# Zero multiplications on TensorE around three stretches of an eight-stage transformer kernel

### What does this kernel compute?

```python
def _L2_attn_ref(x, wq, wk, wv, wo):          # 16 heads of 8, blocks of 64 tokens
    q, k, v = (proj(wq), proj(wk), proj(wv))
    block_scores = jnp.einsum('bhid,bhjd->bhij', q_mean, k_mean) / np.sqrt(D)
    block_mask = block_scores > THRESH
    ...
    attn = softmax(where(full_mask, q @ k.T * SCALE, -inf))
    smask = block_max > THRESH
    attn = jnp.where(sfull, attn, 0.0)
    ...

def _L2_ffn_ref(x, W1, b1, W2, b2):
    def _quantize(W):
        gamma = jnp.mean(jnp.abs(W))
        return jnp.clip(jnp.round(W / (gamma + EPS)), -1.0, 1.0)
    h = jax.nn.relu(jnp.einsum('bsd,fd->bsf', x, _quantize(W1)) + b1)
    return jnp.einsum('bsf,df->bsd', h, _quantize(W2)) + b2

x = x + _L2_attn_ref(_layernorm(x), ...)
x = x + _L2_ffn_ref(_layernorm(x), ...)
x = x + _L3_attn_ref(_layernorm(x), ...)      # rotary, causal, 16 heads of 8
x = x + _L3_ffn_ref(_layernorm(x), ...)       # 8 experts, top 2
```

### Which lines change?

Two more zero products stand at the end of each `layer_norm` with transposes. In the ternary MLP 6 are put ahead of the sum of the weights and 14 ahead of the first products. In the rotated preparation 14 are put between the two halves of the values and 12 behind the second; in the blocked preparation 36 at the end of TensorE's program.

```diff
@@ layer_norm, after the transposes @@
-                hold_clock(pe, c, c.bank(7), 4)
+                hold_clock(pe, c, c.bank(7), 6)
@@ ternary_mlp, block.tensor @@
+            hold_clock(pe, c, c.bank(6), 6)
             pe.wait_ge(step, 3)
             pe.matmul(c.bank(7)[:, 0:2], ones[:, :], sums[:, :], start=True, stop=True).then_inc(sums_ps_ready, 1)
...
+            hold_clock(pe, c, c.bank(6), 14)
             pe.wait_ge(step, 8)
             for g in range(CHUNKS):
                 pe.wait_ge(x_high, g + 1)
@@ rotated_prepare, block.tensor @@
             project(1)
             project(2)
             values(0)
+            hold_clock(pe, c, c.bank(7), 14)
             values(1)
+            hold_clock(pe, c, c.bank(0), 12)
@@ blocked_prepare, block.tensor @@
                 if g % 2:
                     block_masks(g // 2)
             spread_masks(0)
+            hold_clock(pe, c, c.bank(0), 36)
```

### What does the profiler show before the change?

One profiled execution on the slowest core, in us unless ns is written; L12 is line 12 of the kernel. 1 busy time (PEld: TensorE's weight loads), 2 busy tenths in 40 slices (PEclk: granted clock), 3 DMA queues, 4 the chain that ended last, 5 costly groups with the idle time before them and its releaser, 6 DMA issues. The chain is left out here.

```text
span 925.4 us, 18428 instructions; the slowest of 8 cores (910.0 to 925.4 us)
## 1 busy us (share of the span) xinstructions
PE 750.2 (81%) x7376; PEld 444.2 (48%) x7376; DVE 617.2 (67%) x1276; ACT 478.5 (52%) x879; POOL 110.3 (12%) x164
## 2 busy tenths in 40 slices
PE   5866687899999986999752689899997977957868
PEld 2734334555555543788630234444443545621447
DVE  5889564666666656998755898877782147248638
ACT  5355244566666632322370499887888612132543
POOL 0000000011111100421020010201102003000004
PEclk9867988799999997999975599999999997566999
DMA  2000200000000004000148000000000011036000
GB/s 68 1 1 0 65 1 1 1 1 1 1 1 2 1 1 147 1 1 1 62 99 208 1 1 2 2 2 2 3 2 2 3 40 56 20 116 192 2 2 7
DMA packets 21010, 25.97 MB, mean 28 GB/s; under 512 B 3243, under 2 KB 16573, under 8 KB 20798
## 3 DMA queue, kind: packets, MB, share of 16 engines
q1 hardware_dynamic: 20926, 24.79, 9.4%
HBM read 18.76 MB, written 5.24 MB: 26 GB/s over the span
## 5 line engine op out<-in xcount | busy, mean ns | idle before, releaser
L2884 DVE TENSOR_REDUCE blm_tops<-psum 128x16 f32<-128x1024 f32 x128 | 150.3, 1216 | 31.1 <-PE psum L2575 30.7
L2734 ACT ACTIVATE blm_e<-psum 128x512 f32<-128x512 f32 x256 | 136.2, 618 | 6.6 <-PE psum L2599 4.9
L1193 ACT ACTIVATE wide_e<-psum,wide_minus_top 128x1024 f32<-128x1024 f32 x64 | 71.7, 1120 | 59.1 <-DVE wide_minus_top L1279 59.1
L1279 DVE TENSOR_REDUCE wide_minus_top<-psum 128x1 f32<-128x1024 f32 x64 | 75.3, 1219 | 24.0 <-PE psum L1051 23.9
L2575 PE MATMUL psum<-blk_k_stack,blk_q_stack 64*128 64x512 bf16 x256 | 55.5, 428 | 25.6 <-DMA blk_k_stack<-rows_blk 12.9
L1284 DVE COPY wide_et<-psum 128x512 f32<-128x512 f32 x64 | 44.2, 691 | 46.3 <-PE psum L1069 46.3
L111 PE MATMUL psum<-zeros 128*128 128x512 bf16 x188 | 58.0, 451 | 19.0 <-PEq L116 6.1
L2614 PE MATMUL psum<-blm_e,blk_v 128*32 128x256 f32 x1024 | 70.9, 396 | 0.4 <-ACT blm_e L2734 0.3
L2599 PE MATMUL psum<-blk_q_stack,blk_k_stack 64*128 64x256 bf16 x512 | 56.6, 284 | 15.9 <-ACT blk_ut L2753 10.1
L1069 PEld LDWEIGHTS psum<-identity,wide_e 64*128 64x128 f32 x1024 | 42.4, 146 | 32.1 <-issue 30.2
L1087 PE MATMUL psum<-wide_et,wide_v 128*64 128x512 f32 x224 | 55.2, 613 | 0.4
(11 more groups left out here) (403 smaller groups left out, 1482.4 us busy)
## 6 DMA issues: line engine op xcount, KB each, us to landing
moe_w<-in_l1f_weights_dram SPq DMA_DIRECT2D x4, 774.0 KB, 10.2
moe_w<-in_l3f_weights_dram SPq DMA_DIRECT2D x4, 768.0 KB, 8.7
rows_blk<-blk_ut SPq DMA_DIRECT2D x4, 384.0 KB, 3.1
blk_l2a_consts<-in_l2a_consts_dram SPq DMA_DIRECT2D x1, 1089.0 KB, 6.5
rows_blk<-blk_ut SPq DMA_DIRECT2D x4, 256.0 KB, 3.3
blk_q_stack<-rows_blk SPq DMA_DIRECT2D x8, 128.0 KB, 2.9
blk_k_stack<-rows_blk SPq DMA_DIRECT2D x8, 128.0 KB, 2.9
rot_k_stack<-rows_rot SPq DMA_DIRECT2D x8, 128.0 KB, 2.8
```

The source lines that it names most:

```text
L1193: act.activation(e[h][:, :, :], score_ps(T, h), ACT.Exp, bias=minus_top[:, T, h:h + 1], accum_out=l[:, T, h:h + 1]).then_inc(exp_ready, 1)
L1279: dve.tensor_reduce(minus_top[:, T, h:h + 1], score_ps(T, h), AX.XY, ALU.max, negate=True).then_inc(top_ready, 1)
L2734: act.activation(out, shared("exp", n, x, h), ACT.Exp, scale=SCALE).then_inc(exp_done, 1)
L2884: dve.tensor_reduce(tops[n % 2][:, 2 * p:2 * p + 2, t, lo // BLK:(lo + BANK) // BLK], src.rearrange("p h (b j) -> p h b j", j=BLK), AX.X, ...
```

### How fast was the old version?

| what | value |
|---|---|
| median of 3 runs | 929.21 us (925.5 to 936.98) |
| the profiled execution's own time | 927.17 us |
| its span, slowest core (core 1) | 925.4 us |
| spans of the cores | 910.0 to 925.4 us |
| PE busy / DVE busy / ACT busy | 750.2 (81%) / 617.2 (67%) / 478.5 (52%) us |
| zero products (L111) | 188, 58.0 us busy |
| TensorE's mean granted clock, core 1 | 0.886 |

### What happened to the run time?

The edit cost 0.65% of the run time.

The changed kernel is slower. Its median is 940.27 us (930.68 to 982.66, 20 runs) beside 933.44 us for the kernel before (925.5 to 968.43, 20 runs). In some runs of every kernel the cores of one die are slower together at a lower granted clock; ratios leave such runs out, medians do not. The ratio is 1.0065, with a 95% interval of 1.004 to 1.0091; 0.65% of 933.44 us is 6.1 us.

A forecast was written before the change was run, and what follows sets the result against it. The products were taken to gain only through the clock they leave behind and cost only where another engine waits: 929.2 + 3.5 - 1 - 1.5 - 1.5, about 928.7 us, range 920 to 936 us.

The forecast's parts named there:

- The ternary MLP brings about 1 us: Ternary MLP: fourteen products fit TensorE's idle time, first products run at full speed, VectorE's splits pace what follows: about -1 us.
- The layer norms' products, +3.5 us: Block starts behind layer norms: two more products cost 0.43 us, or 0.86 us at half clock, seven times: +3.5 us.
- The blocked preparation, -1.5 us: Blocked preparation: 36 products, about 9.5 us, fit a 12.92 us DMA wait; VectorE's reductions limit the gain: -1.5 us.
- The last values, -1.5 us: Rotated preparation: 14 products fit a 3.94 us wait; values about 2 us shorter, attention may start faster: -1.5 us.
- Slower by half-clock zero products: Strongest slower case: the 36 take 15.4 us, 2.5 over the wait; layer norms cost 6 us: about 940 us.

### Why was the prediction wrong?

The main cause is the ternary MLP. Its 6 and 14 zero products alone made the kernel 0.45% slower (0 to 0.9%, 4.2 us), and with them taken out of the change 0.21% of its 0.65% was left. They lengthen the time from the first ternary product to the next layer norm from 25.7 to 30.0 us in the median of the cores.

The prediction put 928.7 us and no change to speak of; 940.27 us was measured, with 933.44 us for the kernel before in 20 runs (its first three had a median of 929.21, so 4.2 us of the miss are the base). The change is worth +6.1 us (0.40 to 0.91% of the time) instead of -0.5.

- **"The ternary MLP brings about 1 us": the step that failed.** The parts it was made of were right. The 14 zero products fit (3.18 us forecast as 3.0), the first products ran at full clock (4.0 us instead of 5.9), VectorE's splits of the first products' results paced what follows, and the dense small products could not keep the full clock. What was not seen is what these give together. First products that end 1.9 us sooner, in front of a pacer that isn't faster, are 1.9 us more of idleness, and the first split's later end (0.9 us on most cores) made it 3.96 us instead of 1.18. In that wait, or at most 1.9 us behind it, the clock fell, at 7.7 to 8.9 us after the first product instead of 10.9 to 13.0, before the small products could use much of it. With 14 more zero products in that wait and nothing else the fall went back to 11.0 to 12.8 us and the stretch from 30.0 to 26.6 us, which shows it. By the two rates of the small products, 1.45 us a group at full clock and 2.62 us at half, an earlier fall of 3.5 us is worth an estimated 0.8 x 3.5 = 2.8 us. The early fall was there without these products too, but seldom: on 6 of 32 cores in the four kernels that lack them, against 24 of 24 with them and the wait unfilled.
- **A second, smaller part of the same loss was not on the list: VectorE beside GpSimd.** GpSimd's memsets of the next stage's tiles run beside VectorE's splits. In the changed kernel ScalarE's first result came 0.5 us earlier, and VectorE's first cast began 0.1 us behind the start of the first memset. On five of the eight cores it took 2.02 us and ended 0.9 us later than on seven cores of the kernel before, where it took 0.62 us; on the other three it took 1.12 us and ended when it had before. The small products began 0.9 us later for the long one, at a time when every us of delay also cost 0.8 us of full clock: about 1.6 us, by estimate. The same late end was there without the 6 and 14 (on 10 of 32 cores, against 19 of 24 with them and the memsets where they were); why it came more often with them no run shows. With GpSimd's memsets moved behind the last split every cast took 0.42 or 0.43 us, the small products began 1.9 us earlier and the stretch was 26.5 us. This fits the rule in the Trainium skill, "SBUF — State Buffer", section "Who interferes with whom", that a VectorE cast in a two-port mode and a GpSimd instruction exclude each other for the whole of an instruction, whichever came first. The trace agrees in the exclusion: the cast that began at 1.56 us after the first product ended at 3.58, 0.3 us behind the second memset's end, and the third memset took 1.23 us instead of 0.95. It does not agree in the order, as that second memset began 0.8 us after the cast and still went ahead of it. No run here varied the mode.
- **The layer norms' products, +3.5 us: right in kind.** The next block starts 0.43 us later at full clock, read from the trace with these products alone, where VectorE's wait went from 1.60 to 2.03 us. The kernel's time with them alone was 0.12% up (-0.25 to +0.5%), which can't tell 3 us from 1.
- **The blocked preparation, -1.5 us: nothing came of it.** The 36 products fit into the DMA wait (9.02 us on core 1, forecast as 9.5) and raised the clock. Then a wait of 3.96 us followed, and the clock was down within 1.7 us of the first real product on every core (between 1.7 us ahead of it and 1.7 us behind it, in all kernels that had the 36). With the preparations' products alone blocked attention took 260.26 us against 260.20.
- **The last values, -1.5 us: 0.4 to 0.5 us.** With 14 zero products between the halves of the values and 12 behind them, the time from the rotated preparation's first product to its attention was 23.18 us instead of 23.69. The values' products were faster, but the attention's first products wait for DMA; behind the 12 zero products (4.14 us of wait on core 1) the clock fell here too, at the latest 1.0 us behind the attention's first product.
- **Slower by half-clock zero products: it did not happen.** The 36 products got the full clock after 1.7 to 2.5 us on six cores of the changed kernel (0.81 after 3.7 and 4.8 us on the other two), and attention's first product still waited for its DMA behind them.

What stays open: the layer norm ahead of the ternary block took 8.79 us instead of 7.21, of which 0.43 us are its two products at full clock. The rest goes with a fall of the clock inside that norm, on six of the eight cores. In the three kernels with the preparations' zero products that fall came on 18 of 24 cores, in the five without them on 11 of 40 (1 of 8 in the kernel before, and 1, 3 and 3 of 8 in three that had changed nothing ahead of that norm). So it varies between executions, and the preparations' products may bring it more often, at a price of about 1 us; how they would do so 260 us earlier was not tried. Nor was the filled wait tried together with the later memsets, which each took most of the loss away.

### What carries over to other kernels?

Zero products are worth what the real products behind them gain on the critical path, and they gained next to nothing here where a wait of about 4 us stood between the two. Before speeding up a burst of TensorE work, ask who paces the next one: if another engine does, the burst's gain becomes idleness in front of it, and the clock may be gone when the dense work arrives; filling that wait was worth 3.4 us of the stretch here, where the 20 products in front of the first burst had cost 4.4 us. And a wait that ends a block is on the path of every engine, so that two products behind a layer norm cost 0.43 us each time at full clock.

### What was not expected of the hardware?

- The ternary MLP's small products, each with its own weight load, back to back and busy 4.00 of 4.00 us, did not keep the full clock: it fell 3 to 6 us after they began, on every core of the kernel before and on all but one with the idle time filled, and stayed at 0.50 to their end. The Trainium skill, "TensorE: Matmul & The Clock Gate", section "Part 1: The HAM clock gate", says that the gate goes by how busy TensorE has been. The trace agrees in the waits, where the clock fell too; in the small products it fell although the profile's busy time was full.
- The granted clock has a third value in the records, 0.8125. It came between 20 and 182 us of the changed kernel's profiled execution on all cores, in place of 1.0, and 0.50 still came in between; the stretches in it were longer by 2 to 4 us each. The same section of the page "TensorE: Matmul & The Clock Gate" of the Trainium skill tells of such a state, 13/16 of full speed, to which a peak-current limit takes a whole die once three of its cores run dense products. The value agrees. That the whole die has it does not: from 530 to 632 us cores 2 and 3 had it while cores 0 and 1 of their die did not, and one experiment had it on cores 2 and 3 alone. It isn't the change's doing as far as the runs show: it came in profiled executions of three experiments on two to four cores, two of which run the kernel before's program word for word up to there, though not in the kernel before's own.
- A VectorE cast of 128x512 took 0.43, 0.62, 1.12, 1.51, 2.02 or 5.76 us by what GpSimd's memsets did beside it. As the first cast it ended 0.3 us behind the end of the first memset (0.62 and 1.12 us), of the second (1.51 and 2.02 us) or of the seventh and last (5.76 us). The 5.76 us came on one core in two of the experiments, and that core's stretch was 33 us.
